# Rounding the feed-forward weight on ScalarE, and the tokens by two engines

## What was changed

Weight: ScalarE gets a new stage y, one for each row tile. It makes scaled absolute values, lifts each by the three magic constants and drops them again (three roundings), takes the signs and multiplies them by the scale. VectorE's stage Y then joins the three rounded sizes in four instructions, in place of twelve. The three small tiles of Z and the working tiles lie elsewhere. Tokens: ScalarE scales them once, then lifts and drops two of the three roundings; VectorE makes the third in one instruction. The stage lists of all engines, DMA included, are ordered anew, in the loop body too.

```diff
     ("TensorE", "first"):
-        N0' N1' N2' N3' N4' N5' N6' P0' P1' N7' P2' P3' U0' S0' S1' S2' S3' S4' P4' S5' O0' S6' S7' P5' U1'
+        N0' N1' N2' N3' N4' N5' N6' P0' P1' N7' P2' U0' P3' S0' S1' S2' S3' S4' P4' S5' S6' S7' O0' P5' U1'
     ("TensorE", "body"):
...
-        O16 O17 S21 W4 S22 O18 O19 O20 S23 P1' O21 O22 O23 P2' O24 W5 O25 O26 O27 P3' O28 O29 U0' S0' O30
+        O17 S20 O18 S21 S22 O19 O20 S23 P1' O21 O22 W4 O23 O24 P2' O25 O26 O27 P3' O28 S0' O29 W5 U0' O30
...
     ("ScalarE", "first"):
-        N0' N1' N2' N3' K0' K1' N4' K2' K3' N5' N6' C0' N7' C1' U0' C2' V0' S0' S1' S2' L0' C3' E0' S3' L1'
+        K0' K1' N0' N1' N2' N3' K2' K3' N4' N5' N6' L0' L1' y0' N7' C0' L2' L3' U0' V0' C1' C2' y1' S0' S1'
...
     ("VectorE", "first"):
-        A0' A1' I0' B0' B1' A2' A3' N0' B2' B3' A4' A5' A6' B4' A7' N1' B5' Z0' N2' N3' N4' B6' Y0' B7' P0'
-        N5' N6' Y1' P1' N7' C0' P2' C1' C2' V0' P3' S0' S1' S2' D0' R0' D1' S3' S4' Y2' D2' D3' D4' P4' R1'
-        Y3' S5' S6' S7' C3' D5' D6' O0' P5' D7' C4' C5' V1' R2' R3' S8'
+        A0' A1' B0' A2' A3' B1' B2' B3' N0' N1' A4' A5' A6' I0' B4' N2' B5' B6' N3' N4' N5' A7' Z0' P0' N6'
+        B7' P1' N7' C0' P2' Y0' V0' C1' C2' P3' S0' S1' S2' D0' D1' S3' Y1' D2' D3' R0' R1' S4' P4' S5' Y2'
+        S6' D4' R2' S7' O0' D5' C3' Y3' P5' D6' C4' C5' D7' V1' S8' R3'
     ("VectorE", "body"):
...
-        O4 D18 R5 S19 P0' S20 D19 S21 D20 D21 C0' O5 W4 S22 S23 D22 D23 R6 P1' R7 P2' W5 O6 C1' C2' P3' S0'
+        S19 O4 D18 P0' D19 S20 S21 S22 S23 O5 D20 D21 W3 D22 D23 R6 P1' R7 C0' P2' W4 C1' C2' O6 S0' P3' W5
...
+            def round_weight(r):
...
+                for k in range(KT):
+                    nc.scalar.activation(group(w_sizes, k), group(row, k), ACT.Abs,
+                                         scale=w_inv[:, KT * r + k:KT * r + k + 1]).then_inc(w_sized, 1)
+                act.wait_ge(w_sized, KT * (r + 1))
+                lift(0, w_lift)
+                nc.scalar.activation(row, row, ACT.Sign).then_inc(w_signed, 1)
+                drop(0, w_lift)
+                act.wait_ge(w_rounded_done, 3 * r + 1)
+                lift(1, w_lift)
+                act.wait_ge(w_signed, r + 1)
+                for k in range(KT):
+                    nc.scalar.activation(group(row, k), group(row, k), ACT.Copy,
+                                         scale=w_scale[:, KT * r + k:KT * r + k + 1]).then_inc(w_signs_scaled, 1)
+                drop(1, w_lift)
+                lift(2, w_sizes)
+                drop(2, w_sizes)
             def round_tokens(t):
...
-                lift(0, lifted[:, :])
-                drop(0, lifted[:, :])
-                act.wait_ge(token_rounded, 3 * t + 1)
-                lift(1, lifted[:, :])
-                act.wait_ge(token_lifted, 3 * t + 2)
-                lift(2, tokens[:, :])
-                drop(1, lifted[:, :])
-                drop(2, tokens[:, :])
+                nc.scalar.activation(tokens[:, :], tokens[:, :], ACT.Copy, scale=tok_inv[:, t % 2:t % 2 + 1]).then_inc(token_scaled, 1)
+                act.wait_ge(token_scaled, t + 1)
+                for i in range(2):
+                    nc.scalar.activation(lifted[:, i, :], tokens[:, :], ACT.Identity,
+                                         bias=magic[:, 1 + i:2 + i]).then_inc(token_lifted, 1)
+                for i in range(2):
+                    act.wait_ge(token_lifted, 2 * t + i + 1)
+                    nc.scalar.activation(rounded[:, 1 + i, :], lifted[:, i, :], ACT.Identity,
+                                         bias=magic[:, 4 + i:5 + i]).then_inc(token_rounded, 1)
             def quantised_weight(r):
...
-                chained(nc.vector.tensor_tensor(by_group, by_group, grouped(w_inv), ALU.mult))
-                made = [counted(nc.vector.tensor_scalar(w_rounded[:, i, :], row, big, -big, ALU.add, ALU.add))
-                        for i, big in enumerate(ROUND)]
-                low, high = clamp_parts(w_rounded, w_clamped, lambda i: dve.wait_ge(dve_step, made[i]))
-                chained(high)
-                chained(nc.vector.tensor_tensor(w_levels, w_clamped[:, 0, :], w_clamped[:, 1, :], ALU.subtract))
-                chained(nc.vector.tensor_tensor(w_levels, w_levels, w_clamped[:, 2, :], ALU.add))
-                chained(nc.vector.tensor_tensor(w_levels, w_levels, w_clamped[:, 3, :], ALU.subtract))
-                chained(nc.vector.tensor_tensor(w_levels, w_levels, w_rounded[:, 2, :], ALU.add))
-                nc.vector.tensor_tensor(by_group, w_levels.rearrange("p (k i) -> p k i", k=KT), grouped(w_scale),
-                                        ALU.mult).then_inc(w_quant_done, 1)
+                halves, ones, twos = (w_rounded[:, i, :] for i in range(3))
+                dve.wait_ge(w_rounded_done, 3 * r + 2)
+                chained(nc.vector.tensor_scalar(ones, ones, 2.0, 4.0, ALU.max, ALU.min))
+                chained(nc.vector.scalar_tensor_tensor(w_levels, halves, 2.0, ones, ALU.min, ALU.add))
+                dve.wait_ge(w_rounded_done, 3 * r + 3)
+                chained(nc.vector.scalar_tensor_tensor(w_levels, twos, 4.0, w_levels, ALU.max, ALU.add))
+                dve.wait_ge(w_signs_scaled, KT * (r + 1))
+                nc.vector.scalar_tensor_tensor(w_early[:, r, :], w_levels, -GRID_MAX, w_early[:, r, :], ALU.add,
+                                               ALU.mult).then_inc(w_quant_done, 1)
             def grid_tokens(t):
...
+                chained(nc.vector.tensor_scalar(rounded[:, 0, :], tokens[:, :], ROUND[0], -ROUND[0], ALU.add, ALU.add))
```

More of the change, by code:

```diff
@@ L79 @@
     ("TensorE", "first"): """
-        N0' N1' N2' N3' N4' N5' N6' P0' P1' N7' P2' P3' U0' S0' S1' S2' S3' S4' P4' S5' O0' S6' S7' P5' U1'
+        N0' N1' N2' N3' N4' N5' N6' P0' P1' N7' P2' U0' P3' S0' S1' S2' S3' S4' P4' S5' S6' S7' O0' P5' U1'
         O1' O2' S8' S9' S10'""",
     ("TensorE", "body"): """
-        O3 O4 O5 W0 S11 S12 S13 W1 O6 O7 O8 S14 S15 S16 O9 W2 O10 O11 O12 S17 W3 S18 O13 O14 S19 P0' S20 O15
-        O16 O17 S21 W4 S22 O18 O19 O20 S23 P1' O21 O22 O23 P2' O24 W5 O25 O26 O27 P3' O28 O29 U0' S0' O30
@@ L85 @@
-        O31 W6 S1' O32 S2' S3' S4' O33 O34 O35 P4' W7 S5' S6' O0' S7' P5' O1' U1' O2' S8' S9' S10'""",
+        W0 O3 O4 O5 W1 S11 S12 S13 S14 O6 O7 O8 W2 S15 O9 S16 S17 O10 O11 O12 W3 O13 O14 S18 S19 P0' O15 O16
+        O17 S20 O18 S21 S22 O19 O20 S23 P1' O21 O22 W4 O23 O24 P2' O25 O26 O27 P3' O28 S0' O29 W5 U0' O30
+        O31 O32 W6 S1' S2' S3' O33 S4' O34 O35 P4' W7 S5' S6' S7' P5' O0' U1' O1' O2' S8' S9' S10'""",
     ("TensorE", "last"): """
-        O3 O4 O5 W0 S11 S12 S13 W1 O6 O7 S14 O8 O9 S15 S16 W2 O10 O11 S17 S18 O12 S19 O13 O14 W3 S20 S21 O15
@@ L88 @@
-        O16 O17 X0 O18 X1 O19 G0 W4 O20 S22 S23 O21 W5 X2 X3 O22 O23 O24 G1 O25 O26 O27 H0 G2 O28 O29 H1 W6
-        O30 O31 O32 G3 O33 O34 O35 H2 G4 H3 W7 H4 G5 G6 H5 H6 G7 H7""",
+        W0 O3 O4 O5 S11 S12 S13 W1 S14 O6 O7 O8 S15 O9 S16 W2 O10 O11 S17 S18 O12 S19 O13 O14 W3 S20 O15 O16
+        S21 O17 G0 S22 S23 O18 O19 O20 W4 O21 O22 X0 X1 O23 X2 X3 O24 G1 O25 O26 O27 H0 W5 G2 H1 W6 O28 O29
+        O30 O31 O32 G3 O33 O34 O35 H2 H3 G4 W7 G5 H4 G6 H5 H6 G7 H7""",
     ("ScalarE", "first"): """
-        N0' N1' N2' N3' K0' K1' N4' K2' K3' N5' N6' C0' N7' C1' U0' C2' V0' S0' S1' S2' L0' C3' E0' S3' L1'
@@ L92 @@
-        L2' S4' S5' E1' S6' E2' L3' S7' U1' C4' E3' O0' C5' V1' E4' E5'""",
+        K0' K1' N0' N1' N2' N3' K2' K3' N4' N5' N6' L0' L1' y0' N7' C0' L2' L3' U0' V0' C1' C2' y1' S0' S1'
+        S2' S3' y2' E0' S4' S5' C3' y3' S6' E1' E2' O0' C4' U1' S7' E3' E4' C5' E5' V1'""",
     ("ScalarE", "body"): """
-        S8 S9 E6 E7 E8 S10 O1 K0' K1' S11 O2 S12 S13 E9 E10 E11 S14 E12 O3 E13 K2' K3' E14 S15 S16 S17 E15
-        S18 E16 E17 O4 S19 E18 E19 E20 S20 S21 C0' E21 E22 S22 E23 S23 E24 O5 E25 C1' E26 E27 E28 C2' U0' O6
@@ L96 @@
-        E29 E30 E31 E32 E33 E34 V0' S0' S1' E35 C3' S2' S3' S4' E0' O7 L0' L1' E1' E2' S5' S6' S7' O0' C4'
-        L2' U1' L3' E3' E4' C5' V1' E5'""",
+        S8 S9 O1 E6 S10 K0' K1' E7 O2 E8 S11 S12 E9 S13 E10 E11 S14 E12 O3 K2' E13 E14 K3' S15 S16 S17 E15
+        E16 E17 S18 E18 S19 E19 O4 E20 S20 S21 E21 E22 E23 E24 S22 S23 E25 E26 E27 C0' C1' O5 E28 E29 E30
+        C2' E31 U0' E32 O6 V0' S0' E33 E34 C3' E35 S1' S2' S3' E0' O7 S4' L0' L1' S5' S6' E1' S7' E2' L2'
+        L3' C4' E3' U1' V1' C5' E4' O0' E5'""",
@@ L98 @@
     ("ScalarE", "last"): """
[L99 to L102, removed]
+        S8 S9 S10 E6 E7 E8 O1 S11 b0 S12 E9 S13 O2 d0 b1 E10 S14 E11 S15 O3 E12 E13 E14 S16 r0 b2 S17 E15
@@ L103 @@
+        E16 S18 E17 d1 O4 S19 E18 E19 E20 S20 G0 S21 r1 b3 E21 E22 S22 O5 E23 E24 S23 X0 X1 d2 E25 E26 E27
+        X2 X3 r2 E28 E29 b4 G1 d3 O6 E30 r3 b5 E31 E32 E33 G2 d4 E34 E35 r4 O7 G3 f0 d5 b6 r5 f1 f2 d6 b7 G4
+        r6 d7 G5 f3 r7 G6 f4 f5 G7 f6 f7""",
     ("VectorE", "first"): """
-        A0' A1' I0' B0' B1' A2' A3' N0' B2' B3' A4' A5' A6' B4' A7' N1' B5' Z0' N2' N3' N4' B6' Y0' B7' P0'
```

(93 more changed lines are left out.)

## The program it belongs to

```python
x = x + layernorm(attention(layernorm(x), wq, wk, wv, wo))   # x: 1024 x 512, 32 heads, 8 KV heads
x = x + layernorm(ffn(layernorm(x), weight, bias))           # weight: 512 x 512

def _nearest_grid(xs):            # grid: 0, .5, 1, 1.5, 2, 3, 4, 6 and their negatives
    idx = jnp.argmin(jnp.abs(xs[..., None] - FP4_E2_GRID), axis=-1)
    return FP4_E2_GRID[idx]

def fp4_e2_quant_per_token(x):
    x = jnp.clip(x, -3.0, 3.0)
    scale = jnp.max(jnp.abs(x), axis=-1, keepdims=True) / GRID_ABS_MAX
    return _nearest_grid(x / scale) * scale

def fp4_e2_quant_per_group(w, group_size=128):
    wg = w.reshape(-1, group_size)
    scale = jnp.max(jnp.abs(wg), axis=-1, keepdims=True) / GRID_ABS_MAX
    return (_nearest_grid(wg / scale) * scale).reshape(w.shape)

def ffn(x, weight, bias):
    return jnp.einsum('bsi,oi->bso', fp4_e2_quant_per_token(x), fp4_e2_quant_per_group(weight)) + bias
```

## Baseline

| what | before |
|---|---|
| time, median of 3 runs | 1026.41 us (1025.17 to 1026.69) |
| profiled execution: its own time, its span | 1027.44 us, 1025.6 us |
| busy in the span: TensorE, VectorE, ScalarE, GpSimd | 90%, 78%, 55%, 70% |
| 25 to 100 us: busy TensorE, VectorE, ScalarE | 54.3, 66.9, 19.1 of 75 us |
| 200 to 800 us: busy TensorE in each 100 us | 95.5 to 95.8 us |
| 950 to 1000 us: busy ScalarE, GpSimd | 44.8, 44.4 of 50 us |
| ScalarE, one token lift (128x512 to f32), one drop (to bf16) | 0.81, 0.71 us |

### Profiler output for the unedited kernel

How to read it: one execution, slowest core, us unless ns; L and a number is a source line. 1 busy time by engine, 2 the same in 40 slices (tenths; PEclk the granted TensorE clock), 3 DMA queues, 4 the chain that set the end, 5 groups by cost and what they waited for, 6 DMA issues and landing times.

```text
span 1025.6 us, 16546 instructions
## 1 busy us (share of the span) xinstructions
PE 923.1 (90%) x4272; PEld 764.0 (74%) x4272; DVE 804.1 (78%) x1319; ACT 560.6 (55%) x1101; POOL 721.5 (70%) x580
## 2 busy tenths in 40 slices
PE   2876899989998999989998999989998999898964
PEld 2664778878886888878887888878887888686643
DVE  7989777787959686887868696878778795988873
ACT  3133554466545564556555664655446655558984
POOL 5234866678686777678677868677667868777984
PEclk9887999989999999999998999989998999999997
DMA  6104565266625554256615553456525662566401
GB/s 191 60 21 135 149 153 132 52 154 156 152 59 144 140 139 123 61 159 164 150 39 155 152 139 87 111 144 157 131 54 153 156 150 58 145 189 162 104 31 51
DMA packets 153577, 124.61 MB, mean 121 GB/s; under 512 B 33616, under 2 KB 132176, under 8 KB 153552
## 3 DMA queue, kind: packets, MB, share of 16 engines
q1 hardware_dynamic: 153552, 124.33, 47.0%
HBM read 45.48 MB, written 3.28 MB: 48 GB/s over the span
## 4 chain that ended last, share of the span: by engine, by line
PE 73%; DVE 12%; POOL 4%; SPq 3%; issue 3%; DMA 2%; ACT 1%; DVEq 0%; POOLq 0%; ACTq 0%
PE ps_s L605 25%; PE ps_r L657 14%; PE ps_s L628 6%; PE ps_s L630 6%; PE ps_s L629 6%; PE ps_o L642 5%; PE ps_o L644 5%; PE ps_o L643 5%; SPq L488 3%; POOL pT L917 1%; DVE kT_lo L1058 1%; DVE qT_lo L1058 1%; DVE rope_b L1046 1%; DVE rope_b L1047 1%; DVE prob L1074 1%
## 5 line engine op out<-in xcount | busy, mean ns | idle before, releaser
L917 POOL TENSOR_TENSOR pT<-pT,pT_hi 128x512 fp32r<-128x512 f32 x288 | 381.5, 1342 | 139.7 <-ACT pT_hi L792 139.5
L782 ACT ACTIVATE prob<-ps_s,neg_max 128x128 f32<-128x128 f32 (+7 forms) x256 | 188.2, 740 | 157.0 <-DVE neg_max L1069 132.0
L792 ACT CAST pT_hi<-pT 128x512 fp32r<-128x512 f32 x288 | 172.3, 618 | 101.7 <-PE ps_o L644 73.2
L1069 DVE CUSTOM_DVE_ANT_0 ps_s<-ps_s,mask_b 128x128 f32<-128x128 f32 (+7 forms) x256 | 190.2, 768 | 47.9 <-PE ps_s L630 46.4
L1074 DVE STREAM_TRANSPOSE prob<-prob 128x768 f32<-128x768 f32 (+4 forms) x192 | 182.2, 965 | 42.5 <-ACT prob L782 41.6
L628 PE MATMUL ps_s<-kT_hi,qT_hi 128*128 128x512 f32 (+3 forms) x384 | 140.7, 366 | 40.0 <-DVE kT_lo L1058 35.1
L630 PE MATMUL ps_s<-kT_hi,qT_lo 128*128 128x512 f32 (+3 forms) x384 | 139.0, 362 | 0.0
L629 PE MATMUL ps_s<-kT_lo,qT_hi 128*128 128x512 f32 (+3 forms) x384 | 138.8, 362 | 0.0
L605 PE MATMUL ps_s<-xT_hi,wqkv_hi 128*128 128x512 f32 x384 | 121.9, 399 | 13.3 <-ACT prob L782 8.8
L922 POOL TENSOR_TENSOR oT_lo<-o_sb,oT_hi 128x512 fp32r<-128x512 f32 x64 | 83.4, 1303 | 61.5 <-ACT oT_hi L798 60.9
L912 POOL TENSOR_TENSOR rope_a<-rope_a,rope_b 128x1024 f32<-128x1024 f32 (+1 forms) x48 | 98.2, 2046 | 34.9 <-DVE rope_b L1047 34.9
(11 more groups left out here) (104 smaller groups left out, 1600.1 us busy)
## 6 DMA issues: line engine op xcount, KB each, us to landing
pT<-prob SPq DMA_DIRECT2D x192, 128.0 KB, 2.7
pT<-prob SPq DMA_DIRECT2D x192, 96.0 KB, 2.4
inv_b<-inverses SPq DMA_DIRECT2D x64, 256.0 KB, 3.4
pT<-prob SPq DMA_DIRECT2D x128, 112.0 KB, 2.5
pT<-prob SPq DMA_DIRECT2D x128, 80.0 KB, 2.2
stage<-in_L_attn_wq_dram SPq DMA_DIRECT2D x32, 256.0 KB, 2.9
stage<-in_L_attn_wo_dram SPq DMA_DIRECT2D x64, 128.0 KB, 2.8
pT<-prob SPq DMA_DIRECT2D x64, 64.0 KB, 2.1
```

Of the source, the lines that this page charges most:

```text
L782: nc.scalar.activation(to[:, i], src, ACT.Exp, bias=neg_max[:, c:c + 1], scale=-1.0, accum_out=row_sum[:, c:c + 1]).then_inc(exp_done, 1)
L792: nc.scalar.copy(by_quad(pT_hi[:, b % HI_BUFS, :]), pT_block(b).bitcast(F32)).then_inc(pT_hi_done, 1)
L917: nc.gpsimd.tensor_tensor(block, block.bitcast(F32), by_quad(pT_hi[:, b % HI_BUFS, :]).bitcast(F32), ALU.subtract).then_inc(pT_lo_done, 1)
L1069: nc.vector.tensor_tensor_reduce(scores, scores, mask_b[:, SEQ - width:SEQ], -1.0, 3.0e38, ALU.add, ALU.min, neg_max[:, c:c + 1]).then_inc ...
```

## Measured

Run time went up by 0.6%.

The changed kernel takes 1032.76 us (median of 20 runs, 1027.12 to 1036.52) against 1025.51 us before (20 runs, 1023.33 to 1031.77): a ratio of 1.006, interval 1.0049 to 1.0072. It is slower by 7.25 us. Its profiled execution took 1036.52 us, with a span of 1034.4 us, and is the longest of its 20; so sums of spans run a few us over the medians.

The account below looks back on a forecast made before the run. The prediction took VectorE as the limit in the first part and TensorE, busy 95.7%, in the loop. It summed 1026.4 - 12 - 2 - 4 = 1008 us, range 990 to 1022.

Parts of the forecast that it names:

- the first part: First 110 us, where VectorE is the limit: moving weight work to ScalarE saves 12 us, including the scale search moved back.
- the last: Last 80 us: ScalarE drops one of six passes per token tile, but GpSimd is as full, so 2 us saved.
- the loop: Between first and last part, only the order changes: 0.5 us a step shorter, 4 us in all.
- The strongest way to slower: Loop: earlier scores find keys unready, wait grows 3 us a step, 21 over seven; about 1033 us; chance of slower 0.10.
- estimate of 31: First part: ScalarE takes on about 31 us of weight work, which fits into its idle 56 us.
- estimate of 2.4 us a tile: First part: VectorE's four new instructions take 0.3 to 0.75 us each, about 2.4 a weight tile, freeing some 21 us.

## Review

### Why the prediction was wrong

The prediction was 1008 us, faster, as a sum of 12 us off the first part, 2 off the last and 4 off the loop. The first term nearly held, the second came to nothing, the third had the wrong sign and decided the result.

**The loop, predicted 0.5 us a step shorter: the step that failed.** The seven steps took 810.0 us instead of 791.2, 2.7 us longer each. That is the main cause of the measured outcome, and the order of the stages alone makes it: with the loop lists of before put back the changed kernel took 1021.24 us in place of 1032.76 (793.8 us for the seven steps), and with the new loop lists alone the kernel before went from 1026.03 to 1048.72 us (809.4 us for the steps). The prediction looked at the one wait that the profile names in a step, 4.3 us for the keys' low part at the score stage S8, and took it as all that an order can win or lose. The new order did shorten that wait, to 0.7 us on average; it paid elsewhere. Time from the start of a stage to the start of the next, mean of steps two to seven, changed kernel with the old and with the new loop order (U transposes values):

| stages on TensorE | old order | new order |
|---|---|---|
| P5, O0, U1, O1, O2, S8, S9, S10 | 17.00 | 15.69 |
| P3, O28, S0, O29 | 7.59 | 9.20 |
| P4, W7, S7 | 9.63 | 10.43 |
| S17, S18, S19, P0 | 9.19 | 9.99 |
| O5, W0, W1, S13, S14 | 8.28 | 8.95 |

The first row gains 1.3 us, the others lose 3.9. The waits that the profile names show only part of this: over these six steps they come to 5.0 us a step in the new order and 4.3 in the old, 0.75 of the 2.5 us by which the steps differ. Most of the rest lies in delays too short for the wait view: back-to-back stages overlap by 0.16 us in the records, and a stage that starts late by up to that much costs time without any idle being recorded. W1, for instance, starts 0.01 us after its forerunner's end instead of 0.16 before it. Counted against that overlap, stages start late by 6.2 us a step in the new order and 4.3 in the old; about 0.5 us more lies inside the stages. The old order stopped TensorE once a step for long; the new one has it stop briefly at some ten places. The clock is not the cause: over these steps 0.99 of it was granted in the new order, 0.98 in the old.

One thing that the new order makes later stands in VectorE's rows of the loop, changed kernel with the old, then with the new loop order:

```profile
L1094 DVE TENSOR_TENSOR qT_lo<-rope_a,qT_hi 128x1024 fp32r<-128x1024 f32 x28 | 43.6, 1557 | 0.0
L1094 DVE TENSOR_TENSOR kT_lo<-rope_a,kT_hi 128x512 fp32r<-128x512 f32 x14 | 17.0, 1216 | 0.0
```

```profile
L1094 DVE TENSOR_TENSOR qT_lo<-rope_a,qT_hi 128x1024 fp32r<-128x1024 f32 x28 | 61.9, 2210 | 0.0
L1094 DVE TENSOR_TENSOR kT_lo<-rope_a,kT_hi 128x512 fp32r<-128x512 f32 x14 | 24.8, 1774 | 0.0
```

The same low parts of queries and keys, for which the scores wait, take 26 us more over the loop, 3.7 a step. With the new lists alone in the kernel before they take as long (2.21 and 1.77 us each). In the new order a GpSimd instruction is already running when each of the 14 keys' low parts begins; in the old order that is so for seven of them, and the other seven take 0.68 us. How much of the loss this makes no run shows by itself.

**The strongest way to slower, that S0 right behind O28 finds its keys unready.** It named the right stretch, but not the mechanism, and that its 1033 us nearly came out is luck. In the changed kernel S0, the first scores of the next group, waits in none of the seven steps. O28, a product of probabilities with values ahead of it, pays: it starts 1.36 us after P3's end, when VectorE has scaled tile 6's output (402.37 us in the third step) and GpSimd has made the low part of its probabilities (402.52 us). Three runs moved stages here. With VectorE's scaling of tile 6 alone put ahead of the low parts of queries and keys the kernel took 1055.84 us, since that scaling had to wait 2.13 us for tile 5's output, which stands behind the next group's ropes on ScalarE and GpSimd, and the keys waited with it. With tile 5's output also moved ahead of the ropes the kernel took 1041.00 us, and with S0 besides behind 3.8 us of other matmuls 1028.72. So these moves give back 4.0 us of the 11.5 that the new loop costs. The place holds more, for O28 still waits in four of the seven steps of the last run, and P3, O28, S0 and O29 take 8.3 us there against 7.6 in the old order. The other 7.5 us were seen as small stops in the trace and not taken apart by runs. The same moves also shortened the low parts of queries and keys (1.69 and 1.46 us each), so that the two causes are not told apart.

**The first part, predicted 12 us shorter: 10.1.** The trace fits the mechanism, that VectorE was the limit and ScalarE had room. A weight tile costs VectorE 3.4 us, not the 2.4 assumed, against 7.8 before, so 17.6 us were freed instead of 21; ScalarE's share was 29.8 us against an estimate of 31, and VectorE is still busy 65.3 of the 75 us from 25 to 100, with later work moved in. In the five other runs with the new first lists this part took 97.5 to 100.0 us, so the gain lies between 10 and 13. No run separates the moved work from the new order of the first lists. Of the Trainium skill, the page "Perfetto Trace Analysis", section "Optimizing Scalar/DVE Operations", says that moving work from a saturated VectorE to ScalarE may make sense; this part of the trace agrees, with its 10.1 us.

**The last part, predicted 2 us shorter: 0.** ScalarE's token tile went from 4.6 to 3.6 us (five passes near 0.71 in place of six at 0.81 and 0.71), but 124.3 us from S10 to the end stayed 124.3. With the last lists put back as well as the loop's, the kernel took 1028.56 us, 7.3 more than with the loop's alone: the new rounding makes ScalarE wait for VectorE's clamps (12.9 us in all in that run, 2.4 with the new last lists), and the new last order only hides this again.

In sum the change without its new loop order is worth 4.8 us (1026.03 to 1021.24, ratio 0.9958); with it the kernel loses 7.25.

### What to carry to other kernels

A stage list that is ordered anew is a change of its own: time it apart from the instructions, above all where a loop repeats it, since 2.7 us in each of seven steps outweighed 10 us gained once. One long wait a step can be cheaper than ten short ones, and the list of waits shows only part of it (0.75 of 2.5 us a step here); compare start-to-start times of the same stages. Before moving a stage up in an in-order queue, look at what it waits for: everything behind it will wait as well.

### What the runs showed of the hardware

- VectorE's instruction with two bf16 operands in SBUF, 128x512, took 1.67 us beside a GpSimd addition of 1.40 us that began 0.29 us before it, and a like one 0.69 us right after it:

```profile
46.38 1.67 DVE L1160 SCALAR_TENSOR_TENSOR y_acc<-y_acc 128x512 bf16<-128x512 bf16 x1
48.08 0.69 DVE L1162 SCALAR_TENSOR_TENSOR y_acc<-y_acc 128x512 bf16<-128x512 bf16 x1
```

```profile
46.09 1.40 POOL L948 TENSOR_TENSOR rope_a<-rope_a,rope_b 128x512 f32<-128x512 f32 x1 [3.36 <-DVE rope_b L1083]
```

  The Trainium skill, "SBUF — State Buffer", section "SBUF: two separate sides", says that VectorE and GpSimd share one pair of ports which is locked for a whole instruction and not divided; the 0.98 us on top come near that, GpSimd having 1.11 us left when VectorE's instruction begins. The prediction's estimate of 2.4 us a tile took no account of it; on average the first two took 1.18 and 0.93 us and the clamp ahead of them 0.60, where the one at 46.05 us took 0.29, which is the 1.0 us that the estimate missed. Of these twelve instructions the four that began while a GpSimd instruction was running took 1.53 to 1.67 us, the eight others 0.28 to 0.69. The keys' low part in the loop, too, took 1.76 to 1.79 us where a GpSimd instruction had begun 1.05 us before it (all 14 in the new order), and 0.68 where GpSimd's began 0.2 us after it (seven of 14 in the changed kernel with the old loop order).
- An activation of 128x512 that takes both a scale and a bias from SBUF took 0.81 us (before), one that takes only one of them 0.72 (after); 128x128 took 0.39, so the eight short pieces of a weight tile cost 3.1 us, not the 2.4 assumed.
- TensorE's granted clock falls after the one long wait: with the old loop it was 1.00 in the stretch before it and 0.66 in the 5 us behind it, in which S8 to S10 ran, so part of them at the lower of its two levels, 1.2 GHz, and not 2.4 (columns: stretch, then busy time and count of each engine, the clock, DMA share and GB/s):

```profile
547.00:550.00 3.00, 0.00 (x0) 0.00 (x0) 3.00 (x3) 1.62 (x3) 3.00 (x3) 1.00 0.78 198
550.00:555.00 5.00, 4.56 (x20) 4.51 (x21) 3.70 (x8) 1.30 (x3) 4.01 (x3) 0.66 0.55 161
```

  S8, S9 and S10 took 4.35 us from start to start in that order and 3.59 in the new one (means of six steps), so even counting this the old order's single wait was the cheaper one. In the new order the clock falls less often, but it falls too: from 214 to 554 us it stayed at 1.00, and S8 to S10 took 2.84 us in the two steps there; in the next step it fell, though its waits of 1.2 and 0.8 us at U1 and O1 are those of the two steps before:

```profile
214.00:554.00 340.00, 325.26 (x1489) 264.70 (x1487) 269.26 (x411) 184.47 (x373) 247.05 (x172) 1.00 0.50 123
554.00:562.00 8.00, 7.23 (x30) 5.75 (x31) 7.02 (x11) 4.29 (x8) 8.00 (x6) 0.79 0.57 148
```
